# A selective-scan layer: the test for clipping over blocks of four steps, and two input norms from one set of statistics

## The chip, the cores and the metric

The kernel runs on one core of a Trainium2 chip. The metric is the time of the whole program on the device, in microseconds. TensorE (PE) multiplies, VectorE (DVE) and ScalarE (ACT) do element-wise work and read PSUM, GpSimd (POOL) works from SBUF and issues indirect DMAs, SyncE (SP) issues the other DMAs. The engines have queues of their own and meet at semaphores.

## The reference, cut to what matters

The model has two layers over x of shape 8 x 512 x 128. What the change touches is the first half of the first layer:

```
xn = layernorm(x)                          # without weights
x_norm = layernorm(xn) * ni_w + ni_b       # inside the scan layer, again eps 1e-5
z, x_ssm, B, C, dt = split(x_norm @ in_proj_w.T)    # 256, 256, 64, 64, 4
dt = clip(softplus(dt + dt_bias), 0.001, 0.1)
dA = minimum(exp(dt * A), 0.99)            # one per step and head, A = -1, -2, -3, -4 by head
h_t = clip(dA_t * h_(t-1) + x_t (outer) B_t, -10, 10)    # 4 heads, 64 x 64
y_t = C_t . h_t ;  y = y + x_ssm * D
```

Behind it stand a gate with silu(z), two norms, a mixture of eight experts with a shared one on xn, and a second layer with attention and another mixture.

## The kernel before, in words

The program is a row of blocks; a block begins when all engines have ended the one before. The first block (lines 316 to 826) works through the eight sequences. Each has NT = 4 chunks of 128 steps. Because h is clipped only where it passes 10, the kernel computes the scan without the clip, as matrices over a chunk, and computes beside it a bound on |h|. If the bound shows that no clip can bite, the result stands. If not, the second block (lines 831 to 935) does the scan again step by step.

The bound before: |h|^2 is at most (sum of decays times x^2) times (sum of decays times B^2). `decayed_sums` on DVE (line 753) runs four scans of 512 steps in the transposed layout, two for x^2 (one for each pair of heads) and two for B^2, over `dec_bc`, the decay of each step broadcast over 64 partitions by PE (line 483) and copied by ACT (line 633). For that layout PE multiplies x again with transposed result (the first two of four at line 469), and ACT copies and squares it (616, 618, 621). PE turns each scan back (line 556), so that DVE can take the maximum over the steps of a tile (`peak_of`, line 729), and the products of maxima go to `peak` (733).

The order within a sequence is written out by hand in `both_halves(b, nxt)` of each engine. DVE: statistics and application of the first norm for the next sequence (`norms`, steps 0 and 1, lines 95 to 117), the dt chain (685 to 700), the choice of experts (134 to 155), the statistics of the second norm (step 2), `ncum` and `tail` (715, 716), application of the second norm (step 3), two scans, the first masked product (724), and then for each chunk c: a scan (c < 2), the next masked product, the update of the state (774, 776), in chunk 0 the slots of the rows at their experts (`slots_of`, 739 to 745), the output (787 to 794) and `peak_of`. ACT: the two functions of the norm (87, 88), the copies of B, C and dt (600), then copies of z and x in rows (590, 592) among the functions of dt, the copies and squares for the bound, cT (623), and in chunk order the exponentials of the decay matrices (`lmat`, 642). PE: products with the input weights (447, 456), the router (460), the transposed products (469), cumulated sums (473, 474), the decay broadcast (483), the decay matrices (`decays`, 493 and 496), the Gram matrix (505), the places of rows at experts (513 to 518), and per chunk the state's increment h (530), further decays, the output (543, 547) and the transposed scan (556). In the last chunk it also transposes the next sequence's norms (436, 440). POOL multiplies x by D and by the tails (416, 420) and then issues eight indirect DMAs for the rows (407), as soon as the slots are there. SP loads all weights first, then raises `spilled`, for which ACT's first copy waits (line 599), and then stores B and C, xT and the decays of each sequence to DRAM for the step-by-step path.

The second block before: POOL clears the semaphores of the first block and reduces `peak` over the partitions (856), DVE compares (899), and each engine loads the flag and branches. SP loads D as a column (863).

## Time and profile before

| | us |
|---|---|
| median of 3 runs | 1284.46 (1283.59 to 1284.87) |
| profiled execution | 1284.65 |
| its span, first to last instruction | 1281.6 |
| DVE busy | 1066.4 (83%) |
| PE busy | 1099.9 (86%) |
| ACT busy | 746.5 (58%) |
| POOL busy | 296.2 (23%) |
| first block: last DVE operation | 304.5 |
| expert stage: first PE operation | 320.8 |

Busy is the time in which an engine has an instruction in work. Matmuls are pipelined and their ends modelled, so for PE the distance from one start to the next (the pitch) says more than the busy time. The mean granted clock of PE is 0.929 of 2.4 GHz over the span.

### The profile page before, as it was taken

What the parts mean: (1) busy time and instruction counts of PE and PEld (TensorE: products, weight loads), DVE (VectorE), ACT (ScalarE), POOL (GpSimd) and SP (SyncE); (2) the same over time, 40 slices, a digit from 0 to 9 for tenths busy, and PEclk for the clock granted to TensorE, in tenths of its full rate; (3) what the DMA queues carried; (4) which work ended last, traced back from release to release, by engine and by line L of the source; (5) the groups of instructions that cost most, each with busy time, mean ns of one, the idle gap of its engine ahead of it and who ended that gap; (6) DMA issues with size and microseconds to landing.
All of it is one profiled execution on the core that took longest, in us unless ns stands there. A gap on an engine that the chain in (4) does not pass through costs nothing. (4 is left out here: it accounts for less than half of the span.)

```text
span 1281.6 us, 27336 instructions
## 1 busy us (share of the span) xinstructions
PE 1099.9 (86%) x8034; PEld 756.4 (59%) x8042; DVE 1066.4 (83%) x3525; ACT 746.5 (58%) x1513; POOL 296.2 (23%) x756
## 2 busy tenths in 40 slices
PE   2788888894999995487777779999999999999997
PEld 1566666673986663344444346666666666666665
DVE  5688888884886765688888879999999999999996
ACT  1444444350335552222223279999999989999996
POOL 0333344342200001523320032222222222222211
PEclk9899999996899997678888889999999999999999
DMA  6311111120102226223211201111111111111110
GB/s 187 95 54 54 59 58 56 45 75 17 42 27 81 77 82 215 92 81 95 58 52 34 66 19 38 39 44 38 44 39 44 37 45 38 44 38 47 38 47 10
DMA packets 79123, 75.29 MB, mean 59 GB/s; under 512 B 10585, under 2 KB 71538, under 8 KB 78978
## 3 DMA queue, kind: packets, MB, share of 16 engines
q1 hardware_dynamic: 74482, 64.10, 16.0%
q0 software_dynamic: 4496, 9.45, 2.4%
q8 instruction: 68, 1.11, 0.4%
q14 instruction: 77, 0.63, 0.2%
HBM read 42.52 MB, written 31.00 MB: 57 GB/s over the span
## 5 line engine op out<-in xcount | busy, mean ns | idle before, releaser
L1766 ACT ACTIVATE pr<-sm,nmx 128x512 f32<-128x512 f32 x512 | 355.7, 720 | 38.8 <-POOL nmx L1828 32.5
L1779 DVE CUSTOM_DVE_ANT_0 sm<-bank,mask 128x512 f32<-128x512 f32 x512 | 340.7, 684 | 35.6 <-PE bank L1716 25.0
L1735 PE MATMUL bank<-ident,pr 128*128 128x128 f32 x2048 | 319.8, 279 | 12.4 <-ACT pr L1766 7.2
L1735 PEld LDWEIGHTS bank<-ident,pr 128*128 128x128 f32 x2048 | 236.1, 141 | 121.8 <-issue 85.0
L1828 POOL TENSOR_SCALAR nmx<-mx 128x1 f32<-128x1 f32 x512 | 106.3, 208 | 409.6 <-DVE mx L1779 348.0
L1716 PE MATMUL bank<-kx,qx 72*128 72x512 bf16 x512 | 196.4, 384 | 3.1 <-PEq L1238 3.0
L1787 DVE COPY y_all<-bank 128x512 f32<-128x512 f32 x256 | 175.5, 686 | 1.4 <-PE bank L1735 1.4
L1748 ACT COPY y_all<-bank 128x512 f32<-128x512 f32 x256 | 146.1, 571 | 6.9 <-PE bank L1735 6.3
L1678 PE MATMUL bank<-y_all,vpad 128*32 128x256 f32 x2048 | 136.8, 385 | 0.9 <-DVE y_all L1787 0.9
L1345 PE MATMUL bank<-ew,x2T 128*128 128x512 f32 x128 | 81.1, 781 | 23.6 <-DVEq L1544 23.6
L1678 PEld LDWEIGHTS bank<-y_all,vpad 128*32 128x32 f32 x2048 | 53.8, 109 | 63.1 <-issue 40.1
L1310 POOL DMA_INDIRECT ffn<-ys_d,slots x64 | 60.6, 947 | 101.0 <-DVE x L1504 83.1
L407 POOL DMA_INDIRECT xs_d<-xn_all,slots x64 | 66.4, 1037 | 74.4 <-DVE slots L745 57.4
L1105 ACT ACTIVATE sg<-bank 128x256 f32<-128x256 f32 x104 | 39.9, 383 | 70.2 <-PE bank L1041 36.0
L1041 PE MATMUL bank<-w,xT_s 128*128 x144 | 73.8, 594 | 0.0
L1541 DVE SCALAR_TENSOR_TENSOR x<-bank,gw,x 128x128 f32<-128x128 f32 x256 | 69.0, 342 | 4.0 <-PE bank L1345 1.3
L1345 PEld LDWEIGHTS bank<-ew,x2T 128*128 128x128 f32 x128 | 29.5, 242 | 64.2 <-issue 32.7
L1120 DVE COPY xT_s<-bank 128x128 f32<-128x128 f32 x104 | 30.1, 289 | 43.4 <-PE bank L1025 43.2
L642 ACT ACTIVATE lmat<-bank,ncum 128x128 f32<-128x128 f32 x128 | 36.8, 377 | 37.2 <-PE bank L496 28.9
L1716 PEld LDWEIGHTS bank<-kx,qx 72*128 72x128 bf16 x512 | 50.2, 98 | 4.9 <-issue 3.9
L1065 PEld LDWEIGHTS bank<-w,eoT 128*128 128x128 f32 x288 | 37.9, 191 | 21.9 <-issue 21.8
L543 PE MATMUL bank<-xs,mt 128*128 128x64 f32 x256 | 35.0, 281 | 15.4 <-DVE mt L724 15.3
(282 smaller groups left out, 1777.3 us busy)
## 6 DMA issues: line engine op xcount, KB each, us to landing
qx<-q_d SPq DMA_DIRECT2D x128, 72.0 KB
kx<-k_d SPq DMA_DIRECT2D x128, 72.0 KB
mask<-mirror_d SPq DMA_DIRECT2D x16, 448.0 KB, 9.0
q_d<-parts SPq DMA_DIRECT2D x40, 128.0 KB, 2.4
xr<-xs_d SPq DMA_DIRECT2D x72, 64.0 KB, 1.8
ys_d<-yo SPq DMA_DIRECT2D x72, 64.0 KB, 1.7
xT_d<-xT SPq DMA_DIRECT2D x8, 512.0 KB, 2.6
dec_d<-dec_bc SPq DMA_DIRECT2D x8, 512.0 KB, 2.6
```

The source lines that it names most:

```text
L407: nc.gpsimd.indirect_dma_start(xs_d, bass.IndirectOffsetOnAxis(ap=slots[:, b, k, t:t + 1], axis=0), xn_all[:, b * NT + t], None).then_inc( ...
L1041: ins_ = pe.matmul(banks[k % 3], xT_s[:, k % 4], w13[:, bass.ds(slot[k], 1)].rearrange("p a m h -> p (a m h)"), start=True, stop=True)
L1345: i = pe.matmul(banks[2 * (t % 2) + j][:], x2T[:, t * P:(t + 1) * P], ew[:, 4 * j:4 * j + 4].rearrange("p e o -> p (e o)"), start=True, st ...
L1541: i = own2.did(nc.vector.scalar_tensor_tensor(xt, banks[2 * j + e // 4][:, (e % 4) * P:(e % 4 + 1) * P], gw[:, t, e:e + 1], xt, ALU.mult, ...
L1678: i = pe.matmul(banks[6 + hh // 2][32 * j:32 * j + 32, half * 256:half * 256 + 256], vpad[:, b % 2, kt, 4 * j + hh], pT[:, group % 2, j, k ...
L1716: pe.matmul(banks[n % 3], qx[:, s % AHEAD, qt * P:(qt + 1) * P], kx[:, s % AHEAD], start=True, stop=True).then_inc(D["s_ps"], 1)
L1735: i = pe.transpose(bank_of(k)[:, kt * P:(kt + 1) * P], pr[:, k % 4, kt * P:(kt + 1) * P], ident[:])
L1748: nc.scalar.copy(into, of).then_inc(D["by_act"], 1)
L1766: nc.scalar.activation(pr[:, n % 4], sm[:, n % 4], ACT.Exp, bias=nmx[:, n % 4:n % 4 + 1]).then_inc(D["pr_ok"], 1)
L1779: nc.vector.tensor_tensor_reduce(sm[:, n % 4], banks[n % 3], mask[:, h, first:first + S], 1.0, -3e38, ALU.mult, ALU.max, mx[:, n % 4:n % 4 ...
L1787: nc.vector.tensor_copy(into, of).then_inc(D["by_dve"], 1)
L1828: nc.gpsimd.tensor_scalar(nmx[:, n % 4:n % 4 + 1], mx[:, n % 4:n % 4 + 1], -1.0, None, ALU.mult).then_inc(D["sm_ok"], 1)
```

## The change

*The bound.* The sums of x^2 and B^2 are now taken over blocks of BLK = 4 steps. PE multiplies squares in rows (`xs2`, `bc2`) by `in_block`, a 128 x 32 matrix of ones in blocks (`block_sums`, in chunk 2 ahead of the output), and the logarithms of the decays by the same matrix (behind the second decay matrices). ACT squares x and B in rows and makes `fade`, the exponential of the blocks' summed logarithms, in chunk 2 ahead of the third `lmat`. DVE scans over 128 block ends instead of 512 steps, x^2 and B^2 in one scan (a zero in `fade` starts the second), adds the next block's sum to the state at a block's end and takes the maximum in the same operation (`reached`, twice, in chunk 3 ahead of the output). The maxima stay per partition; they are turned by PE and multiplied in the second block. The broadcast, the transposed x, its copies and squares, the four long scans and their transposes are gone.

*The norms.* The variance of the first norm's result is v / (v + eps), so the second norm's scale follows from the first statistics. One call of Ln and Exp on eight columns serves both, and both norms are applied to x. The application of the first norm moves behind the choice of experts.

*The second block.* POOL only clears semaphores. PE turns `peak`, DVE takes maxima and products, PE turns the 16 bounds, DVE takes the maximum and compares.

*Loads and stores.* SP loads `in_block` and four columns of D (`d_col`) in the first block ahead of the rest of x; PE, POOL and ACT wait for 22 loads instead of 17. It stores `xs` and `decay` in rows in place of `xT` and `dec_bc`; the step-by-step path turns them itself.

The core of the diff:

```diff
@@ PE, both_halves
-                        if t >= 2:
-                            pe.wait_ge(pk_ok, b * 4 + 1 + t)
+                        if b and t == 2:
+                            pe.wait_ge(reach_ok, b + 1)
+                        if b and t == 3:
+                            pe.wait_ge(fade_ok, b)
...
-                    for j, (w, k) in enumerate(((w_zx[:, DI:DI + P], 0), (w_zx[:, DI + P:], 1),
-                                                (w_bb[:].rearrange("p a n -> p (a n)"), 6),
-                                                (w_cc[:].rearrange("p a n -> p (a n)"), 7))):
+                    for w, k in ((w_bb[:].rearrange("p a n -> p (a n)"), 6), (w_cc[:].rearrange("p a n -> p (a n)"), 7)):
                         pe.matmul(banks[k][:], w, xhT[:], start=True, stop=True).then_inc(em_ps, 1)
...
-                    for half in range(2):
-                        for t in range(NT):
-                            for j in range(2):
-                                i = pe.matmul(banks[2 + half][HD * j:HD * (j + 1), t * P:(t + 1) * P],
-                                              decay[:, t, h:h + 1].broadcast_to([P, HD]), ident[:],
-                                              start=(t == 0), stop=True, skip_group_check=True)
+                    def block_sums():
+                        pe.wait_ge(sq_ok, b * 2 + 2)
+                        for k in range(3):
+                            for t in range(NT):
+                                cols = slice(k * P + t * (P // BLK), k * P + (t + 1) * (P // BLK))
+                                if k == 1:
+                                    for j in range(2):
+                                        pe.matmul(banks[2][NS * j:NS * (j + 1), cols], bc2[:, t], in_block[:], start=True, stop=True)
+                                else:
+                                    i = pe.matmul(banks[2][:, cols], xs2[:, t, k // 2 * P:(k // 2 + 1) * P], in_block[:],
+                                                  start=True, stop=True)
+                        i.then_inc(sum_ps, 1)
+                    pe.wait_ge(zx_ok, b * 2 * NT + 2 * NT)
+                    for half in range(2):
+                        for t in range(NT):
+                            for j in range(2):
+                                h = 2 * half + j
+                                i = pe.matmul(banks[3][HD * j:HD * (j + 1), half * P + t * (P // BLK):half * P + (t + 1) * (P // BLK)],
+                                              la[:, t, h:h + 1].broadcast_to([P, HD]), in_block[:], start=True, stop=True)
+                    i.then_inc(fade_ps, 1)
...
+                        if c == 2:
+                            block_sums()
...
-                        for t in range(NT):
-                            i = pe.transpose(banks[2 + c % 2][:, t * P:(t + 1) * P], scan_out[:, c, t * P:(t + 1) * P], ident[:])
@@ ACT, both_halves
+                        if c == 2:
+                            act.wait_ge(sum_ps, b)
+                            act.wait_ge(zx_ok, b * 2 * NT + 2 * NT)
+                            nc.scalar.activation(xs2[:], xs[:], ACT.Square).then_inc(sq_ok, 1)
+                            nc.scalar.activation(bc2[:], bcd[:, :, 0:NS], ACT.Square).then_inc(sq_ok, 1)
+                            act.wait_ge(fade_ps, b + 1)
+                            act.wait_ge(reach_ok, b + 1)
+                            of_la = banks[3][:, 0:2 * P].rearrange("p (a k) -> p a k", a=2)[:, :, 1:]
+                            nc.scalar.activation(fade[:, :, :, 1:], of_la.unsqueeze(2).broadcast_to([P, 2, 2, P - 1]),
+                                                 ACT.Exp).then_inc(fade_ok, 1)
@@ DVE
+                        nc.vector.tensor_scalar(nm.var[:, 1], nm.mv[:, :, 1], 1.0 + EPS, EPS * EPS, ALU.mult, ALU.add).then_inc(var_ok, 1)
...
+                    def reached(half):
+                        dve.wait_ge(fade_ok, b + 1)
+                        dve.wait_ge(sum_ps, b + 1)
+                        sums = banks[2][:, half * P:half * P + 2 * P]
+                        own.now(nc.vector.tensor_tensor_scan(ends_at[:, half].rearrange("p k n -> p (k n)"),
+                                                             fade[:, half].rearrange("p k n -> p (k n)"), sums, 0.0, ALU.mult, ALU.add))
+                        for k in range(2):
+                            i = own.did(nc.vector.tensor_tensor_reduce(reach[:, half, k, 1:], sums[:, k * P + 1:(k + 1) * P],
+                                                                       ends_at[:, half, k, 0:P - 1], 1.0, -3e38, ALU.add, ALU.max,
+                                                                       peak[:, (half + k) % 2, b, half:half + 1]))
+                        own.after(i)
+                        dve.sem_inc(gap, 1)
...
+                        if c == NT - 1:
+                            reached(0)
+                            reached(1)
+                            dve.sem_inc(reach_ok, 1)
-                        peak_of(c)
@@ second block
-                nc.gpsimd.partition_all_reduce(peak_all[:], peak1[:], P, bass.bass_isa.ReduceOp.max).then_inc(G["peak_all"], 1)
+                for k in range(2):
+                    i = pe.transpose(banks[0][0:2 * NB, k * P:(k + 1) * P], peak[:, k].rearrange("p b a -> p (b a)"), ident[:])
+                i.then_inc(G["peak_ps"], 1)
+                pe.wait_ge(G["bound_ok"], 1)
+                pe.transpose(banks[1][0:1, 0:2 * NB], bound[:, 2:3], ident[0:2 * NB, 0:2 * NB]).then_inc(G["all_ps"], 1)
```

## Rows read from the trace of the kernel before

**Rows 1.** Busy time per stretch: us, busy us (and instructions) by engine, clock, DMA share, GB/s.
```profile
103.60:138.12 34.52, 29.61 (x197) 22.68 (x196) 29.96 (x113) 15.28 (x48) 12.86 (x15) 0.95 0.15 55
```

**Rows 2.** Groups by shape, first block: count | busy us, mean ns | idle us before, releaser.
```profile
L753 DVE TENSOR_TENSOR_SCAN scan_out<-dec_bc,bT 128x512 f32<-128x512 f32 x16 | 19.7, 1230 | 0.0
...
L729 DVE TENSOR_REDUCE pk<-bank 128x8 f32<-128x512 f32 x32 | 21.8, 682 | 0.0
...
L556 PE MATMUL bank<-ident,scan_out 128*128 128x128 f32 x128 | 20.1, 282 | 0.0
...
L483 PE MATMUL bank<-ident,decay 128*64 128x128 f32 x256 | 15.7, 276 | 0.0
...
L469 PE MATMUL bank<-xhT,w_zx 128*128 128x512 f32 x32 | 19.5, 741 | 0.0
...
L618 ACT ACTIVATE xT<-bank 128x512 f32<-128x512 f32 x16 | 8.8, 608 | 0.0
```

**Rows 3.** Timeline, DVE and ACT: start us, us, engine, line, operation, count [idle before <-releaser].
```profile
105.03 0.17 DVE L101 TENSOR_SCALAR nm_var<-nm_mv 128x4 f32<-128x4 f32 x1
...
105.58 0.64 ACT L600 COPY bcd<-bank 128x264 f32<-128x264 f32 x2
...
108.43 0.17 DVE L688 TENSOR_SCALAR dt_w<-dt_w 128x16 f32<-128x16 f32 x1 [0.28 <-ACT dt_w L605]
...
110.30 0.18 DVE L134 TENSOR_TENSOR rt_lg<-bank,router_b 128x32 f32<-128x32 f32 x1
...
114.50 0.87 DVE L95 BATCH_NORM_STATS2 nm_stats<-xn_all 128x6 f32<-128x128 f32 x4
...
122.30 0.67 DVE L724 SCALAR_TENSOR_TENSOR mt<-lmat,gram 128x512 f32<-128x512 f32 x1
...
136.16 0.41 DVE L787 TENSOR_TENSOR yt<-bank,xd 128x256 f32<-128x256 f32 x1
```

**Rows 4.** Timeline of PE from the first decay matrices on.
```profile
115.34 0.39 PE L493 MATMUL bank<-strict_b,ident_b 128*128 128x512 bf16 x1 [2.23 <-ACT cT L623]
...
117.05 1.92 PE L505 MATMUL bank<-cT,bT 128*128 128x128 f32 x8
118.76 0.61 PE L493 MATMUL bank<-strict_b,ident_b 128*128 128x512 bf16 x1
...
120.46 0.81 PE L518 MATMUL bank<-rep_all,ones 128*128 128x24 f32 x6
121.21 0.65 PE L530 MATMUL bank<-xw,bcd 128*64 128x256 f32 x4
121.79 0.39 PE L493 MATMUL bank<-strict_b,ident_b 128*128 128x512 bf16 x1
...
123.02 1.10 PE L543 MATMUL bank<-xs,mt 128*128 128x64 f32 x8
123.97 0.61 PE L556 MATMUL bank<-ident,scan_out 128*128 128x128 f32 x4
```

**Rows 5.** The page's groups: the custom multiply-and-maximum of the attention.
```profile
L1779 DVE CUSTOM_DVE_ANT_0 sm<-bank,mask 128x512 f32<-128x512 f32 x512 | 340.7, 684 | 35.6 <-PE bank L1716 25.0
```

**Rows 6.** Timeline around the two switches between stages, last sequence first.
```profile
276.53 0.17 DVE L733 TENSOR_TENSOR peak<-pk 128x8 f32<-128x8 f32 x1
...
292.71 0.17 DVE L745 CAST slots<-hl_all 128x8 int32<-128x8 f32 x1
...
302.63 0.96 POOL L407 DMA_INDIRECT xs_d<-xn_all,slots  x1 [0.30 <-issue]
...
319.21 0.15 DVE L899 TENSOR_SCALAR safe<-peak_all 128x1 int32<-128x1 f32 x1 [9.76 <-POOL peak_all L856]
...
320.82 1.28 ACT L1091 ACT_TABLE_LOAD   x1 [25.66 <-PEq L834]
```

**Rows 7.** Timeline of the start: one DMA issue of SP, and ACT's first copy.
```profile
9.89 0.43 SPq L338 DMA_DIRECT2D step_no<-in_step_no  x1
...
37.36 0.66 ACT L600 COPY bcd<-bank 128x264 f32<-128x264 f32 x2 [15.13 <-SPq L368]
```

More of the change, by code:

```diff
@@ L119, in norm_apply, with __init__ @@
     own.after(i)
+class TwoNorms:
+    def __init__(self, sb, name):
+        t = lambda n, *shape: sb(f"{name}_{n}", [P, *shape])
+        self.stats, self.mv = t("stats", NT, 6), t("mv", NT, 2)
+        self.var, self.ln, self.rs, self.t, self.rstd = (t(n, 2, NT) for n in ("var", "ln", "rs", "t", "rstd"))
 class Router:
@@ L630, in both_halves @@
                     nc.scalar.activation(e_tail[:], tail[:], ACT.Exp).then_inc(etail_ok, 1)
-                    for half in range(2):
-                        act.wait_ge(dbc_ps, b * 2 + half + 1)
-                        nc.scalar.copy(dec_bc[:, half], banks[2 + half][:]).then_inc(dbc_ok, 1)
                     for c in range(NT):
@@ L646, in both_halves @@
                         turned(nxt)
-                        assert own.n == 2
+                        assert own.n == 1
                 ahead(act, first_half, both_halves)
@@ new lines, in norms @@
+                        own1.after(i)
+                        dve.sem_inc(gap, 1)
+                        for t in range(NT):
+                            i = own1.did(nc.vector.bn_aggr(nm.mv[:, t], nm.stats[:, t]))
+                        own1.after(i)
+                        own1.did(nc.vector.tensor_scalar(nm.var[:, 0], nm.mv[:, :, 1], EPS, None, ALU.add))
+                        nc.vector.tensor_scalar(nm.var[:, 1], nm.mv[:, :, 1], 1.0 + EPS, EPS * EPS, ALU.mult, ALU.add).then_inc(var_ok, 1)
@@ new lines, in norms @@
+                        own1.after(own1.n)
+                    if step == 1:
+                        dve.wait_ge(rs_ok, b + 1)
+                        own1.now(nc.vector.tensor_tensor(nm.t[:], nm.rs[:], nm.var[:], ALU.mult))
+                        own1.now(nc.vector.tensor_tensor(nm.t[:], nm.t[:], nm.rs[:], ALU.mult))
+                        own1.now(nc.vector.tensor_scalar(nm.t[:], nm.t[:], -0.5, 1.5, ALU.mult, ALU.add))
+                        own1.now(nc.vector.tensor_tensor(nm.rstd[:], nm.t[:], nm.rs[:], ALU.mult))
@@ new lines, in norms @@
+                    if step in (1, 2):
+                        for t in range(NT):
+                            dst = xn_all[:, b * NT + t] if step == 1 else xh[:, t]
+                            i = own1.did(nc.vector.tensor_scalar(dst, x_tile(b, t), nm.mv[:, t, 0:1], nm.rstd[:, step - 1, t:t + 1],
+                                                                 ALU.subtract, ALU.mult))
+                        own1.after(i)
+                        dve.sem_inc(xn_ok if step == 1 else xh_ok, 1)
@@ L666, in norms @@
                     if step == 2:
-                        norm_stats(nc, dve, own1, gap, nm2, lambda t: xn_all[:, b * NT + t], var2)
-                    if step == 3:
-                        norm_apply(nc, dve, own1, nm2, lambda t: xn_all[:, b * NT + t], xh, rs2, b + 1)
-                        dve.sem_inc(xh_ok, 1)
                         assert own1.n == DVE_A1, own1.n
                 def first_half(b):
-                    for step in range(4):
+                    for step in range(3):
@@ L823, in _ @@
                 own.now(nc.vector.memset(counts[:, 0], 0.0))
+                own.now(nc.vector.memset(fade[:], 0.0))
                 assert own.n == DVE_FIRST, own.n
@@ L886, in _ @@
                     with pe.Fori(0, NB) as b:
+                        pe.wait_ge(G["x_in"], b * 32 + 32)
+                        for half in range(2):
+                            for t in range(NT):
+                                pe.transpose(banks[4 + half][:, t * P:(t + 1) * P], x_rows[:, t, half * P:(half + 1) * P], ident[:])
+                                for j in range(2):
+                                    h = 2 * half + j
+                                    i = pe.matmul(banks[6 + half][HD * j:HD * (j + 1), t * P:(t + 1) * P],
+                                                  dec_rows[:, t, h:h + 1].broadcast_to([P, HD]), ident[:],
+                                                  start=(t == 0), stop=True, skip_group_check=True)
+                        i.then_inc(G["xs_ps"], 1)
                         pe.wait_ge(G["y_ok"], b + 1)
@@ L910, in _ @@
                         own.now(nc.vector.memset(h_st[:], 0.0))
-                        dve.wait_ge(G["x_in"], b * 32 + 32)
+                        dve.sem_inc(gap, 1)
+                        dve.wait_ge(G["xs_ps"], b + 1)
+                        dve.sem_inc(gap, 1)
+                        for half in range(2):
+                            own.did(nc.vector.tensor_copy(x_steps[:, half], banks[4 + half][:]))
+                            own.now(nc.vector.tensor_copy(d_steps[:, half], banks[6 + half][:]))
                         dve.sem_inc(gap, 1)
```

154 lines of the change are left out of this document (61 added, 93 removed).

## The prediction

> **What bounds the kernel now.** I read the busy windows first, then the groups by shape, the timeline of one sequence, and last the rows around the two switches between stages. The change touches only the first stage (to 304.5 us of a span of 1281.6) and the short stage behind it that decides between the two scan paths. Everything after 320.82 keeps its instructions, and I leave it at its time.
>
> The first stage works through eight sequences, and one takes 34.52 us [rows 1]. VectorE (DVE) is busy 29.96 us of them and TensorE (PE) 29.61 us, so neither has much room. Which of the two ends last shows at the waits: PE waits 2.23 us for ScalarE's cT ahead of the first decay matrix [rows 4], while DVE goes from its variance (105.03) to the last output of the sequence (136.16, two operations and a maximum behind it) with short waits such as the 0.28 us at 108.43 [rows 3], and the 4.6 us that it is not busy are mostly the steps between its small dependent operations. So DVE's queue sets the period, and PE stands right behind it. The granted clock is 0.95 in the mean over the period [rows 1], that is the lower of its two levels (1.2 GHz) for some 3.4 us; rows 4 show where: the first decay matrices, behind the wait for cT, take 1.71 us and the third 1.23.
>
> The end of the stage is not DVE's. In the last sequence the slots are ready at 292.88, GpSimd (POOL) issues eight indirect DMAs up to 303.59, and the next stage starts at about 309 [rows 6]. So what counts in the last sequence is when the slots come, with 16.2 us behind them. Then the decision: DVE waits 9.76 us for POOL's reduction over partitions, and the expert stage starts at 320.82, 1.6 us after the comparison [rows 6].
>
> **The parts, in one period.** Time 0 is the start of the statistics, 103.60.
>
> *Removed on DVE:* four scans of 1.23 us (pitch 1.14), four maxima of 0.68 (pitch 0.6), two products of 0.19 [rows 2], the second statistics with variance (1.6, as the first) and its refinement (0.8 to 1.0): 9.9 us in all. *Removed on PE:* the transposed scans (128 of 282 ns over eight sequences, modelled 2.5 us a sequence, as pitch 1.8), the decay broadcast (256 of 276 ns overlapped, 1.97), two multiplies for the transposed x (2.4 modelled, 1.8 as pitch) [rows 2]: 5.5 us as pitch. *Removed on ScalarE:* copies and squares of x, the square of B and the copy of the decays, seven of about 0.6 us [rows 2].
>
> *Added on DVE:* one more variance (0.1), and for each half a scan of 256 elements from PSUM (half of 1.14 and a wait: 0.7) and two add-and-maximum of 127 elements. The custom operation takes 684 ns at 512 [rows 5]; at 1.04 ns an element (the slope between the 0.42 of 256 and the 0.68 of 512 elements, rows 3 and 5) 127 take 0.28, as pitch with its accumulator read 0.3. Each half 1.35, both 2.7 us. Bounds: 1.3 (were scan and custom operation to cost as their elements alone) and 4.3 (as at 512). DVE's net is -7.1 us.
>
> *Added on PE:* 32 instructions (16 fp32 multiplies, two passes each) with 64 columns of weights and 32 moving ones for the decays of a block, and 16 with 64 and 16 with 128 columns of weights for the sums. No row has this form. The nearest for 64 columns is the removed broadcast, 32 in 1.85 us net, 0.055 each [rows 2]; for 128 columns with few moving ones it is the row with 24, six in 0.75, 0.11 to 0.125 each [rows 4]. That gives 1.7 for the decays and 0.9 + 1.7 = 2.6 for the sums, 4.3 us. Bounds: half of it, 2.1, if only moving columns counted for part of it, and 32 times 0.125 twice, 8.0, if every instruction cost what the one with 24 columns costs.
>
> *ScalarE:* squares of 1024 and 256 elements and one exponential of 508, by the 0.61 of 512 [rows 2] 1.25 + 0.35 + 0.6 = 2.2 us ahead of the third decay matrix; it has idle time there, and would be late only beyond about 2.5.
>
> Where does this leave the period? Follow the path.
> 1. The statistics end at 1.7. The norm's application no longer stands there, so DVE waits for the copies of B, C and dt, which ScalarE makes only behind the norm's two functions: 1.02 us after the variance, as 105.20 to 106.22 [rows 3]. DVE is at its first dt operation at 2.8, but the exponential stands behind four copies of ScalarE, so the operation behind it starts at 4.1 (before 4.83 [rows 3]): of some 2 us moved away 0.7 are gained, and two new waits take the rest.
> 2. From there la at 5.8, the router from 6.0 to 10.2 (110.30 to 114.50 before [rows 3]). The router's shifted logits free ScalarE at 7.6; with four copies and squares gone ahead of it, cT is there at 8.7 (before 11.7). PE, done at 6.4, waits 2.3 us, about as now, so I let the low clock stay.
> 3. Now PE, by the starts in rows 4: first decays 1.71, Gram matrix 1.71, second decays and places 2.45, block decays 1.7 between them, h 0.58, decays 1.23, first y 0.95: 19.1. Then h 0.55, decays 1.2, y with the state 1.5: second y at 22.4. Then h 0.55, sums 2.6, y with state 1.5: third y at 27.0. The transposes for the next sequence (0.9) and the last y end at 29.4.
> 4. DVE on its side: norm refined and applied 2.1 to 12.3, tail 12.7, xh to 14.2, first masked product at 14.6 (before 18.7 [rows 3]), slots at 18.9, first y at 19.5. From here it waits for PE: 1.4 us at the second y, 1.8 at the third. Third y done 28.2, the two halves 30.9, last y 32.0.
>
> So the period is 32.0 against 34.5: 7.1 us leave DVE and 2.5 arrive, since PE's queue with the narrow multiplies becomes the bound in the middle. Three kinds of sequence: the first, where PE is kept busy up to its decays and I leave the low stretch out on both sides, gains 2.9 by the same path; the six in the middle 2.5 each, 15.0. In the last one the slots count: before they are there 16.35 us behind the end of the seventh (276.53 to 292.88 [rows 6]); now, with no norm ahead, shifted logits at 4.3, cT at 5.7, PE's pieces to h at the upper level 6.8, state and slots 2.0: 14.5, a gain of 1.8. Stage one: 19.7 us.
>
> *Decision.* In place of the reduction by POOL: two transposes (0.5, low clock), a maximum of 256 (0.4), product and maximum 0.4, a transpose 0.3, maximum and comparison 0.4, with waits 2.6 us after 309.2: 311.8, and the 1.6 us behind it: 313.4. Beside it POOL still clears 51 semaphores; they have no row, and by the shortest operation of the page (0.08) they take 4.2 us, to 313.3. Between nothing and 9.6 (all of the present wait) all is possible; I take the start of the next stage at 313.8, 7.0 us earlier.
>
> *Start.* Five DMAs more on SP's queue ahead of x's rest, at 0.47 each by their pitch near 9.89 [rows 7]: the queue is 2.35 us later at x, but DVE's first sequence is 3.1 us shorter, so the table that SP waits for at 19.6 is not later. ScalarE's first copy at 37.36 waits for SP's last issue [rows 7]; it can move by -3.1 to +2.4. x's rest lands later but the weights then follow without the gap that the DMA share has now, so I take 0. SP's copies to DRAM now wait for xs and the decays, both there before the transposed x and the broadcast were, so ScalarE's wait for them in the next sequence is no later.
>
> Sum: 19.7 + 7.0 = 26.7 us. The profiled execution took 1284.65 us (3.05 around its span), the median of the runs is 1284.46, so nothing is to be shifted: **1258 us**.
>
> A rule against the change: the Trainium skill (TensorEngine Tiling (Array Packing), Key Properties) says that a change between tiling modes drains TensorE; the sums go from 128 to 64 columns and back. In rows 4 the h multiplies, 64 columns wide, take 0.58 for four passes of 256, where 0.43 would be the rate of 512-wide ones; an estimate by that page is two more drains of 0.15, 2 us over the run and 1260.
>
> **The rivals.**
> - *B, PE never becomes the bound.* The narrow multiplies cost the lower bound and the stretch of low clock goes, since PE's queue has fewer holes. For it: DVE's queue alone is 7 us shorter. Against it: the wait for cT stays at 2.3. The period loses 2.1 + 1.5 us more, up to DVE's own work: 28.5 to 29.9; seven periods give about 15 us more, 1243.
> - *C, the narrow multiplies cost half as much again*, by drains, issue and stretches of low clock: 2 us more a period, seven times: 1272. Stage one keeps 6 of its 20 us, the decision its 7. For it: the 0.15 us of the drains above, and PE's low clock behind each wait.
> - *D, slower.* The block decays and sums at twice my price (both with the clock at its lower level, or at 0.125 an instruction): 4.3 us more in each of seven periods, all on PE's path, since DVE already waits there. +30 less 26.7: 1288. It decides from 3.8 us more a period on (26.7 / 7). For it: PE's work there is short multiplies behind a wait; against: the weight loads of such rows overlap well.
> - *E, the decision gains nothing* because POOL's clears, not its reduction, fill the 9.76 us: 1265. Against it: the reduction is what DVE waits for by name.
> - *F, the new bound is looser and sends the kernel to the step-by-step path:* thousands of steps of six operations, milliseconds. With dt at most 0.1 and x_ssm of a spread near 0.3, both sums stay near 1 to 5 and their product far below the limit of 99.
>
> **How the numbers follow.** Forecast with its own spread (1250 to 1266) 0.50, B 0.14, C 0.17, E 0.06, D 0.09, no change 0.03, F 0.01. The range leaves out the far half of B and D: 1246 to 1276. A measurement of this kernel tells 0.2%, 2.6 us, from no change. Faster: forecast, B, C, E = 0.87; same 0.04, between C and D; slower 0.09.
>
> **What would show it.** Right: a period of about 32 us; DVE waiting over 1 us for the second and third y; PE hardly idle between cT and the last y; the block sums at 2.6 us and block decays at 1.7; each reach half at 1.3; the expert stage some 4.5 us after the decision stage's start instead of 11.7. Wrong: DVE without waits (B), PE's granted clock low over the sums (C, D), POOL as the last to reach the barrier well after 313 us minus the gain (E).

## The result and the profile after

The changed kernel takes 1244.1 us (median of 4 runs, 1237.0 to 1246.7), the kernel before 1284.2 (1283.6 to 1284.9): a ratio of 0.968, 95% interval 0.9635 to 0.972. A second measurement of the same file, with fresh runs of the kernel before, gave 1244.1 again and 0.970 (0.967 to 0.972). The forecast was 1258 with a range from 1246: the direction was right, the gain of 40 us is half as large again as the 26.7 that the sum gave, and the median lies 2 us outside the range.

| | before | after | gain | forecast |
|---|---|---|---|---|
| profiled execution (span) | 1284.65 (1281.6) | 1237.0 (1235.2) | | |
| first sequence, from ScalarE's first copy to the second statistics | 37.36 to 69.06 | 37.40 to 65.81 | 3.3 | 2.9 |
| six middle sequences | 207.5 | 182.7 | 24.7 | 15.0 |
| last sequence, to the slots | 16.35 | 13.2 | 3.1 | 1.8 |
| slots to the start of the expert stage | 27.9 | 20.05 | 7.9 | 7.0 |
| expert stage to the end of the span | 960.8 | 953.4 | 7.4 | 0 |

The last line needs care. The code there is the same, and the second profiled execution of the changed file took 956.9 there and 1241.9 in all. Both profiled executions are quicker than the median of 1244.1, so the gains in the table are a little larger than those of a typical execution. Up to the start of the expert stage the gain is 39.0 us in the one trace and 37.7 in the other. But part of the last line does come from the change. At the head of the stage behind the experts GpSimd makes a small matrix, for which PE waits, and then fetches rows. Before, after and experiment 3 (GpSimd's reduction put back), in this order:

```profile
495.69 1.28 ACT L1448 ACT_TABLE_LOAD   x1 [4.07 <-PEq L944]
505.24 0.65 POOL L1313 TENSOR_SCALAR minus_b<-ident 128x128 bf16<-128x128 f32 x1 [169.48 <-issue]
505.99 1.94 PE L1326 MATMUL bank<-ident,yn 128*128 128x128 f32 x8 [13.49 <-POOL minus_b L1313]
...
518.75 2.22 DVE L1504 SCALAR_TENSOR_TENSOR x<-ffn,w_two,x 128x128 f32<-128x128 f32 x8 [1.33 <-DMA ffn<-ys_d,slots]
```

```profile
455.75 1.28 ACT L1495 ACT_TABLE_LOAD   x1 [3.23 <-PEq L991]
455.81 0.55 POOL L1360 TENSOR_SCALAR minus_b<-ident 128x128 bf16<-128x128 f32 x1 [159.43 <-POOLq L991]
...
462.64 1.94 PE L1373 MATMUL bank<-ident,yn 128*128 128x128 f32 x8 [9.28 <-DVEq L1525]
...
474.36 2.19 DVE L1551 SCALAR_TENSOR_TENSOR x<-ffn,w_two,x 128x128 f32<-128x128 f32 x8
```

```profile
461.49 1.28 ACT L1490 ACT_TABLE_LOAD   x1 [3.23 <-PEq L986]
...
471.62 0.67 POOL L1355 TENSOR_SCALAR minus_b<-ident 128x128 bf16<-128x128 f32 x1 [167.52 <-issue]
...
486.14 2.21 DVE L1546 SCALAR_TENSOR_TENSOR x<-ffn,w_two,x 128x128 f32<-128x128 f32 x8 [2.27 <-DMA ffn<-ys_d,slots]
```

Counted from ScalarE's table load, GpSimd comes 9.6 us late before, at once after, and 10.1 us late in experiment 3; VectorE reaches the last line shown after 23.1, 18.6 and 24.7 us. The two other kinds of trace agree: experiment 2, which keeps the reduction, has 23.3, and all ten others without it have 18.6. So 4.5 us of the last line are a gain of the change, by the reduction that left GpSimd. Why GpSimd is late there, 170 us behind its last work, stays open. The rest of the last line is spread between executions: from the expert stage on the twelve traces of kernels with the new bound, experiment 3 included, took 950.8 to 959.6 us. Another 1.2 us lie outside the span (1284.65 - 1281.6 before, 1237.0 - 1235.2 after).

The busy windows of two neighbouring periods and of the last of the six, in the columns of [rows 1]:

```profile
96.11:125.95 29.84, 27.15 (x209) 21.52 (x208) 22.99 (x101) 13.02 (x42) 12.30 (x15) 0.94 0.14 46
125.95:157.51 31.56, 29.30 (x211) 23.06 (x210) 22.62 (x100) 13.13 (x42) 12.65 (x15) 0.89 0.13 43
...
218.93:248.55 29.62, 26.96 (x212) 20.70 (x211) 22.84 (x100) 14.78 (x48) 12.32 (x15) 1.00 0.17 55
```

VectorE works 23.0 us instead of 29.96 [rows 1], 7 us less as counted. The period isn't one number any more: the middle ones take 30.30, 29.84, 31.56, 29.84, 31.58 and 29.6 us. What differs is the clock: 0.94, 0.89 in the two long ones, and 1.00 in the last. A *low stretch* is a run of some microseconds in which the granted clock is at the lower of its two levels. The timeline of PE shows where they lie, first a shorter period, then the longer one behind it, last the third output of the period without any, in the form of [rows 4]:

```profile
104.52 0.39 PE L495 MATMUL bank<-strict_b,ident_b 128*128 128x512 bf16 x1 [2.09 <-ACT cT L635]
104.74 1.05 PE L498 MATMUL bank<-upper,la 128*128 128x128 f32 x8
...
109.99 0.65 PE L554 MATMUL bank<-xw,bcd 128*64 128x256 f32 x4
...
118.84 1.08 PE L570 MATMUL bank<-xs,mt 128*128 128x64 f32 x8
...
120.43 1.06 PE L452 MATMUL bank<-ident,xn_all 128*128 128x128 f32 x4
...
134.36 0.61 PE L495 MATMUL bank<-strict_b,ident_b 128*128 128x512 bf16 x1 [2.08 <-ACT cT L635]
134.76 1.92 PE L498 MATMUL bank<-upper,la 128*128 128x128 f32 x8
...
138.88 1.12 PE L530 MATMUL bank<-in_block,la 128*64 128x32 f32 x32
139.93 0.41 PE L537 MATMUL bank<-rep_all,upper 128*128 128x32 f32 x2
...
141.14 0.65 PE L554 MATMUL bank<-xw,bcd 128*64 128x256 f32 x4
...
147.49 1.08 PE L521 MATMUL bank<-in_block,xs 128*128 128x32 f32 x8
148.49 0.66 PE L519 MATMUL bank<-in_block,bc 128*64 128x32 f32 x16
149.08 1.08 PE L521 MATMUL bank<-in_block,xs 128*128 128x32 f32 x8
150.00 1.25 PE L570 MATMUL bank<-xs,mt 128*128 128x64 f32 x8
...
151.99 1.06 PE L452 MATMUL bank<-ident,xn_all 128*128 128x128 f32 x4
...
241.67 1.08 PE L570 MATMUL bank<-xs,mt 128*128 128x64 f32 x8
...
243.08 0.60 PE L452 MATMUL bank<-ident,xn_all 128*128 128x128 f32 x4
```

Three things are to be read here. The wait for cT is 2.1 us in both, and the decay matrices behind it (L495, L498) run at the upper level in the one and at the lower one in the other; by the increment h (L554) PE is 13.88 us behind the period's start in the one and 15.19 in the other, 1.3 later. The block decays are 32 instructions in 1.05 us (138.88 to 139.93), 0.033 each. The block sums go from 147.49 to 150.00, 2.5 us, and a second low stretch lies behind them in five of the six middle periods. In three it covers the third output (150.00 to 151.99, 2.0 us, and 1.4 in the period without it), in two it begins only at the output's end (118.84 to 120.43, 1.6). It stands at no place in the prediction.

VectorE in the shorter period and at the head of the next:

```profile
120.68 0.42 DVE L816 TENSOR_TENSOR yt<-bank,xd 128x256 f32<-128x256 f32 x1 [1.60 <-PE bank L574]
...
121.81 0.68 DVE L776 TENSOR_TENSOR_SCAN ends_at<-fade,bank 128x256 f32<-128x256 f32 x1
122.52 0.29 DVE L779 CUSTOM_DVE_ANT_0 reach<-bank,ends_at 128x127 f32<-128x127 f32 x1
...
124.82 0.42 DVE L816 TENSOR_TENSOR yt<-bank,xd 128x256 f32<-128x256 f32 x1 [0.35 <-DVE peak L779]
...
128.75 0.18 DVE L718 TENSOR_TENSOR dt_w<-bcd,head_rows 128x16 f32<-128x16 f32 x1 [1.14 <-ACT bcd L618]
...
129.89 0.17 DVE L721 TENSOR_SCALAR dt_w<-dt_w 128x16 f32<-128x16 f32 x1 [0.75 <-ACT dt_w L623]
```

Its waits are 1.60 us for the third output (1.4 in the period without a low stretch, 2.5 in the long ones), 1.14 for ScalarE's copy of B, C and dt, and 0.75 for the first exponential. The reach takes 2.7 us for both halves (121.81 to about 124.5) and holds the queue for 3.0, up to 124.82, as the next operation waits 0.35 for its result. Last the switch between the stages, where [rows 6] had 9.76 us and 320.82:

```profile
278.32 0.41 DVE L938 TENSOR_REDUCE by_head<-bank 16x4 f32<-16x256 f32 x1 [3.34 <-PE bank L908]
...
279.56 0.14 DVE L943 TENSOR_SCALAR safe<-bound_all 1x1 int32<-1x1 f32 x1
...
281.83 1.28 ACT L1138 ACT_TABLE_LOAD   x1 [16.98 <-PEq L863]
```

### The profile page after: what moved, and what is told of

Its sections match the earlier page's. It is cut to its first block and busy times, and to the rows that moved or that the text cites. A ratio compares the mean times of both kernels' runs of the same rounds, so it can differ in the third digit from the quotient of the medians.

```text
span 1235.2 us, 27363 instructions
## 1 busy us (share of the span) xinstructions
PE 1077.5 (87%) x8141; PEld 742.9 (60%) x8141; DVE 1010.2 (82%) x3433; ACT 727.5 (59%) x1465; POOL 292.1 (24%) x755
## 5 line engine op out<-in xcount | busy, mean ns | idle before, releaser
L1392 PE MATMUL bank<-ew,x2T 128*128 128x512 f32 x128 | 76.3, 740 | 21.5 <-DVEq L1591 21.5
L423 POOL DMA_INDIRECT xs_d<-xn_all,slots x64 | 63.0, 984 | 45.5 <-DVE slots L768 28.5
L1167 DVE COPY xT_s<-bank 128x128 f32<-128x128 f32 x104 | 30.1, 290 | 43.8 <-PE bank L1072 43.5
L1247 DVE TENSOR_TENSOR eo<-sg,bank 128x256 f32<-128x256 f32 x104 | 43.5, 419 | 3.1 <-ACT sg L1152 1.9
L1112 PE MATMUL bank<-w,eoT 128*128 x288 | 44.2, 276 | 1.1 <-ACT eoT L1144 1.1
```

The lines of the kernel that those rows point to most:

```text
L1112: ins_ = pe.matmul(banks[4 + k % 2][:, 0:DM], by[:, k % 3, m * P:(m + 1) * P], w, start=(m == 0), stop=(m == 1))
L1392: i = pe.matmul(banks[2 * (t % 2) + j][:], x2T[:, t * P:(t + 1) * P], ew[:, 4 * j:4 * j + 4].rearrange("p e o -> p (e o)"), start=True, st ...
```

## The experiments

Times are medians; the ratio is to the kernel before in runs of the same chip. "Period" is the distance between the starts of the statistics in the profiled execution.

**1. The changed kernel once more.**

> The changed kernel once more, as it is. Theory 1 (stage one and decision give a fixed gain, the rest is where the low clock happens to lie in the stages that did not change): expert stage starts at 281 to 284 us again, total 1237 to 1247, the stages behind it 952 to 961 us. Theory 2 (the change itself shortens the later stages): the stages behind it take 953 us again, as in the first profile, against 961 before.

1244.1 us, 0.970 (0.967 to 0.972), profiled 1241.9. Periods 31.3, 31.6, 29.6, 31.6, 29.6. The two lengths appear again at other places, so what decides between them is not the data of a sequence. Of the long ones the first has a low stretch at the decay matrices alone, and there h is 1.65 us later than in the periods without any. The stages behind took 956.9 us, between the two theories; a part of theory 2 is right, as the 4.5 us above show.

**2. The second norm alone.** The kernel before, with the one change:

```diff
-rsqrt_by_exp(nc, act, own, nm1, var1, rs1, b + 1)
-rsqrt_by_exp(nc, act, own, nm2, var2, rs2, b + 1)
+rsqrt_by_exp(nc, act, own, nm, var_ok, rs_ok, b + 1)   # TwoNorms, statistics once
```

> The kernel before with the norms of the change alone. Theory 1 (DVE's queue sets the period before the change): the second statistics (1.6 us), a refinement (0.8) and the wait at ncum (0.7) go, two waits at the dt chain come (1.1 and 0.5 more), period 34.5 to about 32.9, total about 1272. Rival (the new waits take all): period 34.3 or more, total 1283. Rival (PE sets the period): no change either.

1268.9 us, 0.988 (0.986 to 0.990), against 1272 of theory 1. Two neighbouring periods:

```profile
98.11:131.12 33.01, 28.02 (x197) 21.16 (x196) 28.27 (x100) 14.69 (x46) 12.88 (x15) 1.00 0.16 57
131.12:164.13 33.01, 29.66 (x197) 21.73 (x196) 28.20 (x101) 14.68 (x46) 12.86 (x15) 0.95 0.16 57
```

VectorE has 1.7 us less than in [rows 1] and the period is 1.5 shorter (33.01). The second of the two has a low stretch at the input projections, the first has none, and they are equally long; at the decay matrices none of the periods has one any more, and this gave nothing on top. There VectorE's queue set the period, and the stretch lay beside it. Some 15 of the 40 us are the norm's, the rest that of the bound and the decision.

**3. The decision by GpSimd as before**, in the changed kernel; the product over heads is left out, the comparison is with the largest peak.

```diff
-pe.transpose(...); DVE: reduce, product, reduce; pe.transpose(...); DVE: reduce
+nc.gpsimd.partition_all_reduce(peak_all[:], peak1[:], P, bass.bass_isa.ReduceOp.max)
```

> The changed kernel, but the decision by POOL's reduction over partitions as before; the product over the heads is left out of the bound. Theory 1: the expert stage starts 7.3 us later than in the changed kernel, 1251. Rival (POOL's clears and block ends fill the same time): no change, 1244.

1252.7 us, 0.976 (0.9745 to 0.978). From the slots to the expert stage 27.5 us instead of 20.05. The reduction takes its old time again:

```profile
277.11 0.19 DVE L936 TENSOR_REDUCE peak<-peak 128x1 f32<-128x32 f32 x1 [2.72 <-PEq L284]
287.09 0.15 DVE L938 TENSOR_SCALAR safe<-peak_all 128x1 int32<-128x1 f32 x1 [9.79 <-POOL peak_all L889]
```

So 7.5 us in the trace come from there, and GpSimd's clears, the rival E, don't hide them. On top come the 6 us behind the experts that the section above shows. Between the medians lie 8.6 us, less than both together, so in a typical execution part of it is lost again; where, no trace shows.

**4. Block decays and block sums both earlier**: decays ahead of the first decay matrix, sums right behind the Gram matrix, the squares behind e_ct on ScalarE.

```diff
+block_decays()
 decays(0)
 ...
 i.then_inc(g_ps, 1)
+block_sums()
 decays(1)
```

> The changed kernel with the block decays ahead of the first decay matrices on PE (into its wait for cT), the squares right behind e_ct on ACT, and the block sums behind the Gram matrix instead of ahead of the third output. Theory 1 (PE's narrow multiplies ahead of the third output hold DVE up by 2.0 us, and elsewhere DVE's queue bounds): wait for the third output gone, period near 28, total 1228 to 1232. Rival (PE's whole queue bounds, wherever the multiplies stand): the same work comes 1.5 us later at h, period stays 29.8 or more, total 1244. Rival (the low stretch of the clock at the decay matrices goes as PE's hole is filled): period 28 in all sequences, none of 29.5 or more.

1244.6 us, 0.970 (0.968 to 0.972): no gain, and its theory 1 missed. The wait for the third output is gone (0.24), but in four of five periods VectorE waits 1.4 to 1.8 us at the second masked product instead:

```profile
115.56 0.69 DVE L755 SCALAR_TENSOR_TENSOR mt<-lmat,gram 128x512 f32<-128x512 f32 x1 [1.83 <-ACT lmat L657]
```

The place of the sums alone doesn't explain this. Four of the five periods have a low stretch over the first decay matrices, three of them from the input projections on; they take 30.8 to 30.9 us. The fifth has it at the projections only, waits 0.29 us there and takes 29.3. So this run tests place and clock together.

**5. Block sums twice**, in place.

```diff
 if c == 2:
     block_sums()
+    block_sums()
```

> The changed kernel with the block sums multiplied twice (the second time over the first, same result), at the same place ahead of the third output. In the changed kernel's trace PE works without a gap from the first decay matrix (released by ACT's copy of cT) to the projections of the next sequence, and the block sums take 2.5 us of that. Theory 1 (that run of PE sets the period, so what stands in it is paid in full): 2.5 us in each of seven periods and once in the last sequence ahead of the reach, +20 us, 1264 us, and periods of about 32.8 us. Theory 2 (VectorE sets the period and the sums fit beside it, as a rival to the prediction had it): 1244 us and periods of 30.3 us; in between if only part is covered.

1274.6 us, 0.993 (0.990 to 0.996), 30 us slower than the changed kernel, more than the 20 of theory 1. PE, behind the sums, then VectorE, in one period:

```profile
128.31 0.66 PE L519 MATMUL bank<-in_block,bc 128*64 128x32 f32 x16
128.89 1.69 PE L521 MATMUL bank<-in_block,xs 128*128 128x32 f32 x8
130.39 1.95 PE L571 MATMUL bank<-xs,mt 128*128 128x64 f32 x8
...
133.34 0.42 DVE L817 TENSOR_TENSOR yt<-bank,xd 128x256 f32<-128x256 f32 x1 [5.80 <-PE bank L575]
```

The wait rises from 1.60 to 5.80: 2.5 us for the sums and 1.7 because the whole third output, and the last of the sums, now lie in the low stretch. PE's block sums ahead of the third output are on the path, and in full.

**6. Block sums behind the third output.**

```diff
-if c == 2:
+if c == NT - 1:
     block_sums()
```

> The changed kernel with the block sums of PE behind the third output instead of ahead of it, still ahead of the next sequence's transposes. It tells two places apart. Theory 1 (the period is set by PE's unbroken run up to the next sequence's projections): VectorE's wait of 1.6 us for the third output goes, but the sums still stand ahead of the transposes, so the wait comes back as a wait for the projections at the head of the next sequence and the period stays at 30.3 us: 1244 us. Theory 2 (the wait for the third output is itself on the path, as the prediction counted it): 1.6 us less in each of seven periods and in the last sequence, 1232 us, periods of 28.7 us.

1231.7 us, 0.960 (0.957 to 0.962), 12 us better than the changed kernel: theory 2, the one that the prediction had used. Three of five periods have clock 1.00 and 28.5 us, 1.1 less than the changed kernel's periods of 29.6 with this clock; two have a low stretch, now at the decay matrices alone, and 30.1:

```profile
92.84:121.32 28.48, 25.87 (x209) 20.18 (x208) 23.00 (x100) 12.89 (x42) 12.29 (x15) 1.00 0.14 48
121.32:151.45 30.13, 27.52 (x210) 21.77 (x208) 22.83 (x101) 13.00 (x42) 12.53 (x15) 0.94 0.14 47
```

The wait for the third output is 0.24, and for a result of VectorE itself; the one at the head of the period stays at 1.14, and theory 1 had it grow. The latter is ScalarE's order, not PE's.

**7. ScalarE's router exponential behind bT and cT.**

```diff
-act.wait_ge(rt_sh, b + 1); activation(rt.ex, rt.sh, Exp)
 copy(bT); copy(cT)
+act.wait_ge(rt_sh, b + 1); activation(rt.ex, rt.sh, Exp)
```

> The changed kernel with ScalarE's Exp of the router moved behind its copies of bT and cT. In the changed kernel's trace ScalarE waits 0.94 us for VectorE's routing ahead of those copies, while PE stands still for 2.08 us for cT. Theory 1 (PE's unbroken run from cT to the next projections, with this hand-off, sets the period): the run starts 1.0 us earlier in each sequence, periods of 29.3 us, 7 to 8 us less in all, 1237 us. Theory 2 (VectorE sets the period, and what PE gets earlier is only waited away): 1244 us.

1236.5 us, 0.965 (0.960 to 0.969); the runs spread from 1232.6 to 1248.9, so the 7.6 us against the changed kernel are not certain. In the trace the one period with clock 1.00 takes 29.53, and those of the changed kernel 29.62 and 29.63: 0.1 of the 1.0 us that theory 1 wanted. Its PE rows say why:

```profile
103.90 0.39 PE L495 MATMUL bank<-strict_b,ident_b 128*128 128x512 bf16 x1 [0.93 <-ACT cT L633]
...
109.21 0.41 PE L537 MATMUL bank<-rep_all,upper 128*128 128x32 f32 x2 [0.98 <-DVE tail L749]
```

The wait for cT halves (2.09 to 0.93), and a new one of 0.98 us for VectorE's tail opens in front of the places. So in this kernel the path runs along VectorE to the tail, then in PE's queue up to the third output, then back to VectorE.

**8. Block decays alone earlier**, into the wait for cT.

> The changed kernel with the block decays (1.05 us of PE) moved from behind the second decay matrix to ahead of the first, where PE stands still for 2.08 us for cT. Theory 1 (PE's unbroken run sets the period): the block decays leave that run and fit into the gap, 1.05 us less in each period, 1236 us; VectorE's first masked product isn't later. Theory 2 (VectorE sets the period): 1244 us. If filling the gap keeps the clock up too, the low clock stretch behind it goes and the periods lie all near 29.

1239.1 us, 0.965 (0.963 to 0.967). Periods 30.0 to 31.0, and in each of the five that the trace separates a low stretch lies somewhere. The 5 us are between the two theories, and a shorter wait for cT did not keep the clock up.

**9. Block decays twice**, in place (`for half in (0, 1, 0, 1)`).

> The changed kernel with the block decays multiplied twice at their place behind the second decay matrix (same result). The runs so far: the third output is waited for by 1.6 to 2.5 us in nearly every period, the block sums moved behind it gave 1.35 us a period back, the block sums doubled cost 3.8 us a sequence, of which 2.5 are their own time and the rest a low clock behind them. Theory 1 (whatever PE does ahead of the third output is on the path): the doubled block decays cost their own 1.05 us in seven periods and the last sequence, 8.4 us, 1252.5 us, and up to 1.5 us more in each where a low clock stretch follows them, as after the doubled sums, so up to 1265. Theory 2 (they stand beside VectorE's work, as a rival to the prediction had narrow multiplies): 1244 us.

1248.3 us, 0.971 (0.968 to 0.974): +4.2 between the medians, and in the profiled executions the slots come 6.3 to 7.6 us later than in the two of the changed kernel. Half to nearly all of their 1.05 us a sequence is on the path.

**10 and 11. Two versions to beat both kernels.** "best" has late sums and, on ScalarE, the copies of B, C and dt ahead of the next norm's functions:

```diff
-if nxt is not None:
-    rsqrt_by_exp(...)
 (copies of bcd); zx_out(0)
-zx_out(1)
 activation(dt_w[:, 1], dt_w[:, 0], Exp)
+zx_out(1)
 ...
 zx_out(2)
+if nxt is not None:
+    rsqrt_by_exp(...)
```

> A version meant to beat both kernels: the block sums behind the third output (as in the run before), and on ScalarE the inverse roots of the next norm moved from ahead of the copies of bcd to behind the third copy of zx, and the first Exp of dt ahead of the second copy of zx. With late sums alone VectorE waited 1.14 us for the copy of bcd and 0.75 us for that Exp in each period of 28.5 us, both behind ScalarE's other work. Theory 1 (VectorE's chain sets the period now): both waits go but for some 0.5 us, 1.3 us less in seven periods, and the first wait isn't there in the last sequence: 9 us less, 1222 us, periods of 27.2 us. Theory 2 (PE's unbroken run from cT to the next projections sets it once the sums are behind the third output): cT comes earlier too as it hangs on the same chain, but PE's 26.2 us of work in 28.5 leaves 1 us at most: 1225 to 1231 us.

1217.0 us, 0.947 (0.944 to 0.950), the quickest kernel of this study, 5 us better than its theory 1. All five periods are 26.84 to 26.86 with clock 1.00.

"best_all" adds 7 and 8:

> As the version with late sums and the two moves on ScalarE, and with both moves that start PE's run earlier: the router's Exp behind the copies of bT and cT, and the block decays into the gap ahead of the first decay matrix. Theory 1 (VectorE sets the period): nothing more than without them, 1222 us. Theory 2 (PE's run sets it): up to 2 us a period more than without them, 1210 to 1215 us. A low clock stretch that falls on a place that VectorE waits for can take 1 to 1.5 us back in a period, as after the block decays were moved alone.

1224.3 us, 0.952 (0.948 to 0.955): no gain over "best", by the medians 7 us slower though the intervals touch, with every move that was to start PE's run earlier. First a period of "best", then two of "best_all":

```profile
92.23:119.07 26.84, 25.34 (x209) 20.35 (x208) 22.95 (x100) 13.11 (x43) 12.30 (x15) 1.00 0.15 51
```

```profile
65.39:95.30 29.91, 28.54 (x209) 23.05 (x208) 23.04 (x100) 13.07 (x43) 12.33 (x15) 0.89 0.13 45
95.30:122.15 26.85, 25.46 (x210) 20.46 (x209) 22.97 (x101) 13.20 (x44) 12.31 (x15) 1.00 0.15 49
```

Where the clock stays up the two are equal (one period of 27.28 apart), so PE's earlier work gains nothing there, as theory 1 had it with VectorE setting the period. In two of the five periods the clock falls, and they cost 3 and 4.6 us more.

**12. The wait for cT filled** with the multiplies for B and C done twice.

> The changed kernel with both wide multiplies for B and C transposed (bank from w_bb and from w_cc, 0.94 us each) done twice, the second over the first. The 1.9 us of extra work lie in the 2.08 us in which PE waits for ScalarE's copy of cT, which itself waits for the router's logits, so nothing on the path is later. It tells what brings the stretches at the lower clock. Theory 1 (they follow where PE stands still or does narrow work, and cost 1.7 us at the decay matrices in two of six periods and 0.5 at the third output in all): with the gap filled the stretches at the decay matrices go, no period is above 30 us, the granted clock over the periods rises from 0.89 to 0.94 towards 1.00, and the time falls by 3 to 6 us to about 1240. Theory 2 (they come whatever PE does there): the same mixture of 29.8 and 31.6, 1244 us. If the extra work is on the path after all, periods are 1 to 2 us longer, up to 1256 us.

1243.4 us, 0.968 (0.9666 to 0.9694): no change. The wait shrinks to 0.72, the extra work is off the path (undisturbed period 29.6), and three of five periods still take 31: their low stretches lie behind the block sums, and once at the wide multiplies themselves. At the decay matrices none of the five has one, against two of six and three of five in the two traces of the changed kernel. So the wait for cT isn't what brings the stretches behind the sums; whether it brings those at the decay matrices stays open.

## Why the prediction missed, step by step

Three steps failed, each with a share of the 13 us between the forecast gain and the measured one: the low clock kept in every period, the price of the block decays, and the later stages left at their time.

**What bounds the kernel: right before, half right after.** VectorE's queue set the period before; experiment 2 shows it, as 1.7 us less of it gave 1.5. After, PE holds VectorE up at the third output, as forecast, but ScalarE's order at the head of the period is on the path too: experiment 10 takes 1.65 us a period out of it.

**VectorE's net: right as busy time.** -7.1 forecast, 29.96 to 22.99 measured, both reach halves 2.7 together; with the wait for their own results they hold the queue 3.0 us.

**Block decays: mis-sized.** 32 instructions at 0.055 made 1.7 us; they take 1.05, 0.033 each. The price came from the removed broadcast. In the changed kernel they alternate between the two halves of the output partitions, as the broadcast did. Some 0.65 us a period, 4 us over the six, 5 over all eight sequences.

**Block sums: right by size**, 2.5 against 2.6 (0.6 for 64 columns and 1.9 for 128). The eight instructions with 128 columns take 1.01 us ahead of the change to 64 columns and 0.91 behind it. The Trainium skill (TensorEngine Tiling (Array Packing), Key Properties) says that a change between tiling modes drains TensorE; by these rows at most the difference of the two, 0.1 us of the 0.3 that were feared, came on top of a sequence, and the sums as a whole stayed below their price. The estimate of 1260 has nothing for it here.

**"I let the low clock stay": the first step that failed.** It put 1.4 us of low clock on PE's path at the decay matrices in every period. In the trace the stretch was there in two of six, and put h 1.3 us back (13.88 to 15.19). Four times 1.3 are 5.2 us. The trace of before already spoke against "in every period": there too the stretch moved. Of its six middle periods three have it at the decay matrices; the one from 172.63 to 207.17 has it at the projections, runs the decay matrices at the upper level and is no shorter, 34.54:

```profile
178.79 1.91 PE L469 MATMUL bank<-xhT,w_bb 128*128 128x512 f32 x2
...
184.38 0.39 PE L493 MATMUL bank<-strict_b,ident_b 128*128 128x512 bf16 x1 [0.53 <-ACT cT L623]
```

Against this stands the stretch behind the block sums, which was not foreseen. Compared with the 29.6 us of the period without a stretch it makes some 0.7 us in three periods and 0.2 in two, 2.5 us. So the two long periods come within 0.4 of the forecast 32.0 partly by luck, since 0.7 of their length is this stretch.

By these terms 5.2 + 3.9 - 2.5 = 6.6 of the 9.7 us that the middle sequences gained beyond the forecast. The rest, some 0.5 us a period, are small steps: VectorE at la 5.5 us behind the period's start instead of 5.8, cT at 8.4 instead of 8.7; the later decay matrices 1.1 instead of 1.2 and an output with the state 1.4 instead of 1.5, each priced too high; the reach 0.3 too low. They don't add up to it in full.

**The waits of VectorE: two of three right.** The third output is waited for (1.4 to 2.5; forecast 1.8), the head of the period too (1.14, then 0.75). The second output, forecast at 1.4, is not waited for (0.24, for VectorE's own result), or 1.06 where the decay matrices are slow: again the clock. Experiments 5 and 6 show that the third wait is on the path, both ways.

**First and last sequence:** 3.3 instead of 2.9, and 3.1 instead of 1.8. In the last one the slots follow 13.2 us behind the start; it holds the same cheaper block decays (0.65), and what the other 0.7 are stays open.

**Decision: right**, 7.9 against 7.0 with the way there, shown by experiment 3.

**The later stages "at their time": wrong, by a term put at nothing.** The instructions there are the same, but GpSimd no longer comes late to the stage behind the experts, and VectorE is 4.5 us further there. Nothing in the prediction asked what the removed reduction costs later on. Beside this, the stages differ by up to 9 us between traces of kernels with the same code there (950.8 to 959.6), and the range had no room for that either.

**The rivals.** The number of B, 1243, is the one measured, but that is partly luck: narrow multiplies were cheaper, 3.6 in all and not its 2.1, the stretch at the decays went in four periods, PE still holds VectorE up by 1.4 us and more, and 4.5 us of the gain lie in a stage that B doesn't touch. Its 15 us more also belong to its period of 29.9 alone; with its 28.5 they would be some 24. C and D were out by their first term, E by experiment 3, and the time rules out F.

**What stays open** is what decides in which period the clock falls, and where. Filling the wait for cT took the stretch from the decay matrices in five periods of five but left those behind the sums; with earlier block decays every period still has one somewhere; "best" never has it in the periods, and "best_all", with PE's waits shortened further, has it in two of five. Each of these is one trace. Open too is why GpSimd comes late where it has done the reduction.

## What to carry to other kernels

Price a low clock stretch as something that comes or goes: work the period out once with it and once without, and keep both ends in the range, since after an edit it can move to where it costs more (the third output here) or vanish. Look at several periods of the trace before doing so: here the kernel before had it at different places too. Work that nothing needs soon belongs behind what the busiest queue waits for: the same block sums cost 1.1 us a period more ahead of the third output than behind it, at the same clock. And read what the engine in between, here ScalarE, does ahead of the copy that is waited for; its order alone was worth 1.65 us a period. Last, when an operation leaves an engine, compare that engine's arrival in later stages too: here 4.5 us lay 170 us behind its last work.

## What the runs showed of the hardware

- fp32 multiplies with 64 columns of weights and 32 moving ones go at 0.033 us an instruction in a row (32 in 1.05 us, alternating between two halves of the output), those with 128 columns at 0.11 to 0.13 (8 in 0.91 and 1.01 us).
- With the block sums doubled, the low clock covers more behind them: the last third of the sums takes 1.69 instead of 1.08 us and the third output's first part 1.95 instead of 1.08 or 1.25.
- PE's granted clock changes with edits that add or remove nothing on PE: with only the norms changed (experiment 2) four of five periods have 1.00, where the kernel before has 0.95 or less in all six, and "best" has 1.00 in all five where the version with late sums alone has it in three.
- A GpSimd that did a reduction over partitions in the decision began its next work 9.3 to 10.1 us behind the stage's start (three kernels), one that did not 0.1 us behind it (eleven traces); all had been idle for 158 to 170 us before.
